# Relative attention: value product in quarters, corner bias added by VectorE, probabilities scaled by GpSimd

### What is the reference?

```python
rel_idx = jnp.arange(L)[:, None] - jnp.arange(L)[None, :] + (L - 1)
rpe = rel_emb[:, rel_idx]
rpe_q = rpe[:hf // 2]
rpe_k = rpe[hf // 2:hf]
rpe_v = rpe[hf:]
logits = (jnp.einsum('bhdi,bhdj->bhij', q, k) + jnp.einsum('bhdi,dij->bhij', q, rpe_k)
          + jnp.einsum('bhdi,dij->bhij', k, rpe_q))
attn = jax.nn.softmax(logits, axis=3).astype(jnp.float32)
wv = jnp.einsum('bhij,bhdj->bhdi', attn, v)
wve = jnp.einsum('bhij,dij->bhdi', attn, rpe_v)
out = (wv + wve).transpose((0, 3, 1, 2)).reshape(bs, L, C)
```

### What was edited?

The value and position products are formed in four column pieces of 187 (the third begins at 373, the last at 559) on 32 output rows each, the output tile is 128 x 187, and its store is four transfers to a scratch tensor of another layout. The corner bias is added to the scores in PSUM by VectorE ahead of the maximum. The scaling by the reciprocal of the sum moves from VectorE to GpSimd.

```diff
...
 SKEW_ROW = BANK + P
+QUARTER = (L + 3) // 4
+QUARTERS = (0, QUARTER, HALF, HALF + QUARTER - 1)
 
...
         relv_pad = [a.sb(f"relv_pad{i}", [P, SKEW_TILES, 2 * HD]) for i in range(2)]
-        o_sb = a.sb("o_sb", [4 * HD, HALF])
+        o_sb = a.sb("o_sb", [P, QUARTER])
         nmax = [a.sb(f"nmax{i}", [P, TILES]) for i in range(2)]
...
                     if old is not None:
-                        sp.wait_ge(s_full, old.n * T + NS)
+                        sp.wait_ge(biased, old.n * NS + NS)
                     for t in range(NS):
...
                     sp.wait_ge(o_copied, old.turn + 1)
-                    for half in range(2):
-                        sp.dma_start(scratch["rel_out"][bass.ds(old.turn, 1), :, half, :].squeeze(0),
-                                     o_sb[half * 2 * HD:(half + 1) * 2 * HD, :]).then_inc(o_stored, 16)
+                    for q, c0 in enumerate(QUARTERS):
+                        c1 = (QUARTERS + (L,))[q + 1]
+                        sp.dma_start(scratch["rel_out"][bass.ds(old.turn, 1), :, c0:c1].squeeze(0),
+                                     o_sb[q * 2 * HD:(q + 1) * 2 * HD, 0:c1 - c0]).then_inc(o_stored, 16)
 
             turns(sp, body)
-            sp.wait_ge(o_stored, PAIRS * 16)
+            sp.wait_ge(o_stored, PAIRS // 2 * 4 * 16)
 
...
                                       v_tok[:, :, bass.ds(now.n * HD, HD)]).then_inc(v_ready, 1)
+                for t in range(T):
+                    pool.wait_ge(rs_ready, now.n * T + t + 1)
+                    apart(pool, passed)
+                    nc.gpsimd.tensor_scalar(probs[now.slot][:, t, 0:L], probs[now.slot][:, t, 0:L],
+                                            rsum[now.slot][:, t:t + 1], None, ALU.mult).then_inc(scaled, 1)
 
...
                     pe.wait_ge(exp_done, now.n * T + t - 1)
-                if t == 0:
-                    pe.wait_ge(bias_in[now.slot], now.turn * (16 * NS) + 16 * NS)
                 for c0, c1 in ((0, BANK), (BANK, L)):
-                    first = max(c0, L - SKEW_W[t]) if t < NS else L
                     mm = nc.tensor.matmul(s_ps[i][:, c0:c1], lhs[now.slot][0:NPART * QD, t * P:(t + 1) * P],
-                                          rhs[now.slot][:, c0:c1], start=True, stop=first >= c1)
-                    if first < c1:
-                        b0 = first - (L - SKEW_W[t])
-                        mm = nc.tensor.matmul(s_ps[i][:, first:c1], K["ident"][:], bias[now.slot][t][:, b0:b0 + c1 - first],
-                                              start=False, stop=True)
+                                          rhs[now.slot][:, c0:c1], start=True, stop=True)
                 mm.then_inc(s_full, 1)
...
                 for j in tiles:
-                    for half in range(2):
-                        nc.tensor.matmul(o_ps[half * 2 * HD:(half + 1) * 2 * HD, 0:HALF], v_pad[old.slot][:, j, :],
-                                         probsT[old.slot][:, j, half * HALF:(half + 1) * HALF],
+                    for q, c0 in enumerate(QUARTERS):
+                        nc.tensor.matmul(o_ps[q * 2 * HD:(q + 1) * 2 * HD, 0:QUARTER], v_pad[old.slot][:, j, :],
+                                         probsT[old.slot][:, j, c0:c0 + QUARTER],
                                          start=(j == 0 and old.slot == 0), stop=False, skip_group_check=True)
...
                 for j in range(NS):
-                    for half in range(2):
-
-                        lo, hi = half * HALF, min((half + 1) * HALF, (NS - j) * P)
+                    for q, lo in enumerate(QUARTERS):
+                        hi = min(lo + QUARTER, (NS - j) * P)
                         if lo < hi:
-                            mm = nc.tensor.matmul(o_ps[half * 2 * HD:(half + 1) * 2 * HD, 0:hi - lo], relv_pad[old.slot][:, j, :],
+                            mm = nc.tensor.matmul(o_ps[q * 2 * HD:(q + 1) * 2 * HD, 0:hi - lo], relv_pad[old.slot][:, j, :],
                                                   shearT[:, j, lo:hi], start=False, stop=(old.slot == 1), skip_group_check=True)
...
                 nc.vector.reciprocal(rsum[now.slot][:, t:t + 1], sums[now.slot][:, t:t + 1]).then_inc(rs_ready, 1)
-                dve.wait_ge(rs_ready, n)
-                nc.vector.tensor_scalar(probs[now.slot][:, t, 0:L], probs[now.slot][:, t, 0:L],
-                                        rsum[now.slot][:, t:t + 1], None, ALU.mult).then_inc(scaled, 1)
 
...
                         dve.wait_ge(s_full, now.n * T + t + 1)
+                        if t < NS:
+                            if t == 0:
+                                dve.wait_ge(bias_in[now.slot], now.turn * (16 * NS) + 16 * NS)
+                            corner = s_ps[t % 2][:, L - SKEW_W[t]:L]
+                            nc.vector.tensor_tensor(corner, corner, bias[now.slot][t][:], ALU.add).then_inc(biased, 1)
+                            dve.wait_ge(biased, now.n * NS + t + 1)
                         if t == 0 and not now.early:
...
                     if not old.early:
-                        dve.wait_ge(o_stored, old.turn * 32)
-                    nc.vector.tensor_copy(o_sb[:], o_ps[0:4 * HD, 0:HALF]).then_inc(o_copied, 1)
+                        dve.wait_ge(o_stored, old.turn * 64)
+                    nc.vector.tensor_copy(o_sb[:], o_ps[:, 0:QUARTER]).then_inc(o_copied, 1)
 
...
         scratch["rel_probs"] = nc.dram_tensor("rel_probs", (2, SKEW_TILES, P, SKEW_ROW), F32, kind="Internal").ap()
-        scratch["rel_out"] = nc.dram_tensor("rel_out", (PAIRS // 2, 2 * HD, 2, HALF), F32, kind="Internal").ap()
+        scratch["rel_out"] = nc.dram_tensor("rel_out", (PAIRS // 2, 2 * HD, L), F32, kind="Internal").ap()
         rel_projection(nc, io, K, scratch, v_tok, rel96, relv)
...
```

More of the change, by code:

```diff
@@ L654, in rel_attention @@
         names = ("r_full", "r_copied", "a_full", "a_copied", "s_full", "max_ready", "exp_done", "rs_ready",
-                 "scaled", "t_full", "v_ready", "o_full", "o_copied", "o_stored", "filled", "passed")
+                 "scaled", "t_full", "v_ready", "o_full", "o_copied", "o_stored", "filled", "passed", "biased")
         (r_full, r_copied, a_full, a_copied, s_full, max_ready, exp_done, rs_ready,
-         scaled, t_full, v_ready, o_full, o_copied, o_stored, filled, passed) = (a.sem(n) for n in names)
+         scaled, t_full, v_ready, o_full, o_copied, o_stored, filled, passed, biased) = (a.sem(n) for n in names)
         NS, T = SKEW_TILES, TILES
@@ L966, in _ @@
             sp.dma_start(cols[:], io["relout_gn"]).then_inc(w_in, 16)
-            sp.dma_start(o[:], scratch["rel_out"].rearrange("(b q) r h c -> (q r) b (h c)", b=B)).then_inc(w_in, 16)
+            sp.dma_start(o[:], scratch["rel_out"].rearrange("(b q) r c -> (q r) b c", b=B)).then_inc(w_in, 16)
         @block.tensor
```

### What did one profiled run look like?

One profiled execution on the slowest core, in us unless ns is written; L12 is line 12 of the kernel. 1 busy time (PEld: TensorE's weight loads), 2 busy tenths in 40 slices (PEclk: granted clock), 3 DMA queues, 4 the chain that ended last, 5 costly groups with the idle time before them and its releaser, 6 DMA issues. The chain is left out here.

```text
span 3337.6 us, 45781 instructions
## 1 busy us (share of the span) xinstructions
PE 2765.1 (83%) x15370; PEld 1785.6 (53%) x15370; DVE 1724.6 (52%) x3615; ACT 1273.8 (38%) x2637; POOL 209.0 (6%) x248
## 2 busy tenths in 40 slices
PE   5399999999479997775888599999859999995793
PEld 3244444444268886442444356666536666663682
DVE  3356556566441633453234377777647677754123
ACT  2145555554212421232422145555415555552241
POOL 0000000000014031000000000000010000001422
PEclk8589999999779998896966699999969999996896
DMA  2344444444131630000100303123033323211571
GB/s 91 107 131 134 137 133 135 137 138 126 56 138 55 204 107 15 2 0 19 32 0 0 124 22 137 69 82 125 1 89 83 77 65 84 62 26 43 170 228 53
DMA packets 165017, 286.66 MB, mean 86 GB/s; under 512 B 44268, under 2 KB 124388, under 8 KB 160756
## 3 DMA queue, kind: packets, MB, share of 16 engines
q1 hardware_dynamic: 151364, 262.71, 25.1%
q0 software_dynamic: 6144, 12.60, 1.3%
q10 hardware_dynamic: 7360, 9.44, 0.9%
HBM read 167.63 MB, written 79.86 MB: 74 GB/s over the span
## 5 line engine op out<-in xcount | busy, mean ns | idle before, releaser
L2893 ACT ACTIVATE lstm_gate<-lstm_g_ps,lstm_bias 128x373 f32<-128x373 f32 x368 | 209.7, 573 | 249.9 <-PE lstm_g_ps L2854 235.6
L930 DVE TENSOR_REDUCE rel_nmax<-rel_s_ps 128x1 f32<-128x746 f32 x192 | 179.2, 933 | 195.4 <-PE rel_s_ps L787 151.2
L3492 DVE TENSOR_REDUCE caus_nmx<-caus_a_ps 128x4 f32<-128x512 f32 (+5 forms) x352 | 215.9, 642 | 106.2 <-PE caus_a_ps L3308 103.5
L894 ACT ACTIVATE rel_probs<-rel_s_ps,rel_nmax 128x746 f32<-128x746 f32 x192 | 169.6, 883 | 253.0 <-DVE rel_nmax L930 150.2
L2854 PE MATMUL lstm_g_ps<-lstm_state,lstm_w 128*128 128x373 f32 x640 | 253.7, 478 | 6.7 <-DVE lstm_state L2976 4.1
L3443 ACT ACTIVATE caus_probsT<-caus_s_ps 128x512 f32<-128x512 f32 (+4 forms) x352 | 189.4, 558 | 149.0 <-PE caus_s_ps L3327 145.5
L2848 PE MATMUL lstm_g_ps<-lstm_xm,lstm_w 128*128 128x373 f32 x512 | 202.3, 477 | 0.0
L3308 PE MATMUL caus_a_ps<-caus_ks,caus_qs 96*128 96x128 f32 (+6 forms) x768 | 180.7, 327 | 10.6 <-DVE caus_nmx L3492 10.4
L3327 PE MATMUL caus_s_ps<-caus_qs,caus_ks 98*128 98x128 f32 (+6 forms) x768 | 186.2, 333 | 0.5 <-ACT caus_probsT L3443 0.4
L798 PE MATMUL rel_t_ps<-tower_ident,rel_probs 128*128 128x128 f32 x1152 | 166.8, 283 | 5.7 <-DVE rel_probsT L693 5.7
L2854 PEld LDWEIGHTS lstm_g_ps<-lstm_state,lstm_w 128*128 128x128 f32 x640 | 121.8, 191 | 86.9 <-DVE lstm_state L2976 4.7
(11 more groups left out here) (481 smaller groups left out, 5191.7 us busy)
## 6 DMA issues: line engine op xcount, KB each, us to landing
lstm_row<-gates SPq DMA_DIRECT2D x16, 1536.0 KB, 13.8
moe_w<-in_moe_w SPq DMA_DIRECT2D x38, 578.0 KB, 3.8
moe_ew<-in_moe_w SPq DMA_DIRECT2D x33, 578.0 KB, 3.8
caus_qs<-caus_xh SPq DMA_DIRECT2D x128, 93.2 KB, 2.1
caus_ks<-caus_xh SPq DMA_DIRECT2D x128, 93.2 KB, 2.1
lstm_row<-gates SPq DMA_DIRECT2D x8, 1152.0 KB, 7.3
moe_x<-moe_xs SPq DMA_DIRECT2D x71, 128.0 KB, 3.7
moe_ys<-moe_yo SPq DMA_DIRECT2D x71, 128.0 KB, 1.7
```

The costliest lines, as they stand in the source:

```text
L894: nc.scalar.activation(probs[now.slot][:, t, 0:L], s_ps[t % 2][:, 0:L], ACT.Exp, bias=nmax[now.slot][:, t:t + 1], accum_out=sums[now.slot] ...
L930: nc.vector.tensor_reduce(nmax[now.slot][:, t:t + 1], s_ps[t % 2][:, 0:L], AX.X, ALU.max, negate=True).then_inc(max_ready, 1)
L2893: nc.scalar.activation(gate[x % 3][g][:], g_ps[n % RING][:, 0:HALF], ACT.Tanh if g == 2 else ACT.Sigmoid, bias=b[:, e, g:g + 1]).then_inc( ...
L3492: nc.vector.tensor_reduce(nmx[0:rows, slot, heads[0]:heads[-1] + 1, t:t + 1], heads_of(bank[0:rows, :], heads, k1 - k0), AX.X, ALU.max, ne ...
```

### How fast was the old version?

| | us |
|---|---|
| median of 3 runs (lowest, highest) | 3345.01 (3342.49, 3347.61) |
| the profiled execution, its own time | 3339.35 |
| span of its trace | 3337.6 |
| busy in 400 to 600 us, within the attention: TensorE | 187.39 |
| VectorE | 121.25 |
| ScalarE | 103.15 |
| GpSimd | 2.67 |

### What was predicted before the run?

TensorE was taken to bound the kernel: 5 us off leaves about 14.8 us, with gaps 17 us per turn against 21.1; 4.1 us less over 32 turns is 130 us, giving 3215 us, range 3120 to 3300.

### Faster or slower?

The kernel now needs 0.84% more time.

The change makes the kernel slower: 3371.23 us median (3369.39 to 3376.14), against 3342.56 us (3340.54 to 3347.61) for the kernel before on the same chip. The ratio is 1.0084, with a 95% interval of 1.0073 to 1.0095, a loss of 28.7 us. From the first exponent of the stage to the last (191 tiles of six to a turn) a turn takes 22.24 us instead of 21.06 us. That is read from the two profiled executions, whose spans (3376.9 and 3337.6 us) lie 39.3 us apart, rather more than the medians do; 1.18 us times 32 turns is 38 us of it, so nearly all of the loss lies in these turns.

The account below looks back on a forecast made before the run.

Parts of the forecast that it names:

- The relief of TensorE: Per turn: corner-bias products off TensorE (4.2 us), value products at best halved (2.35 us); 5 of 6.6 us taken, leaving about 14.8.
- The step of the forecast that failed most: Per turn: from about 14.8 us of TensorE work to a turn of 17 us, expecting more gaps than today's 1.4 us.
- may fall with them: TensorE's clock may fall with the gaps; one of two turns before was granted 0.92 instead of 1.00; no time assigned.
- GpSimd's scaling: Six scalings of 746 columns per turn on GpSimd, 0.8 to 1.5 us each, 5 to 9 us per turn, lengthening the chain.
- The forecast's way to be slower: GpSimd's scaling takes 3 us or more, transposes and copies wait, turn 24 us, about 3435 us; chance of slower 0.10.
- the best case: Value products on TensorE, 4.7 us per turn, spread over four column groups instead of two: at best halved, 2.35 us.
- VectorE's sum: Per turn VectorE loses the scaling (3.7 us), gains four adds out of PSUM (about 1.9 us), and stands near 11 us.

### Why was the prediction wrong?

The forecast was 3215 us, 130 us faster; the kernel measured 3371.23 us, 28.7 us slower than before (ratio 1.0084, 1.0073 to 1.0095). The relief of TensorE was judged rightly. Two costs were missed that together exceed it: a clock that fell to half, and a scaling on GpSimd that took longer than its estimate.

**The main cause is TensorE's clock.** With the change TensorE waits where it did not before: 2.73 to 3.19 us for a scaling in one turn, 1.38 to 1.66 us for a load in the next, where the kernel before had no wait of 1 us (400 to 600 us). Around such waits its granted clock drops from 1.00 to 0.50, and it stays there for about half of the time (0.76 on average in this stretch; 0.98 before). With nothing changed but 20 spare transposes per turn, whose results are not used, put into these two waits, the clock was 0.99 and the kernel took 3269.18 us, 104 us better than without them (each against the kernel before run beside it). With the scaling back on VectorE the same filling won 75 us. The step of the forecast that failed most is its last: it went from 14.8 us of TensorE work to 17 us per turn, which leaves 2.2 us for all gaps and for the clock. It named the clock, which "may fall with them", but gave it no price; the filling alone shortened the turn by 3.5 us, from 22.24 to 18.75 us.

**The other cost is GpSimd's scaling, a term of the sum that was sized too small.** The forecast priced the scaling of 746 columns at 0.8 to 1.5 us, from a copy of 768 columns that took 826 ns. It takes 2156 ns. TensorE's transposes wait for it, and with them the next scores. With the scaling alone put back on VectorE the changed kernel took 3315.43 us, 29.4 us faster than before instead of 28.7 us slower: 58 us. In the kernel before, the same move alone cost 67 us. With TensorE's waits filled the scaling still costs 28.5 us (3269.18 against 3239.83 us, each against the kernel before run beside it). The loss takes both costs: without either one of them the kernel is faster than before, by 75.7 us with the waits filled, by 29.4 us with the scaling on VectorE. The forecast's way to be slower, a scaling of 3 us or more for which every tile's transposes wait, had the chain right; 2.16 us was enough, because the clock fell as well.

**The relief of TensorE was right, even cautious.** TensorE was forecast to go from 19.8 us of busy time per turn to 14.8 us. With the waits filled, it was busy for 170.47 of 200 us, which is 16.0 us of a turn of 18.75 us; about 2.5 us of that are the spare transposes (8 took 1.04 us and 12 took 1.53 us), leaving about 13.5 us. At the clock it was granted, the changed kernel took 155.91 / 200 x 22.24 = 17.3 us for the same work. The difference, 3.8 us per turn or some 120 us in 32 turns, agrees with the 104 us that the filling gave back.

**The quarters give most of what was hoped.** At nearly full clock the value products of six tiles took 6 x 0.46 = 2.8 us per turn, against 6 x 0.79 = 4.7 us in halves; the forecast had 2.35 us as the best case. The lines are of the kernel with filled waits and of the kernel before, from 200 to 600 us; a tile has 8 and 4 instructions:

```profile
L832 PE MATMUL rel_o_ps<-rel_probsT,rel_v_pad 128*32 128x187 f32 x1024 | 59.0, 333 | 0.0
```

```profile
L825 PE MATMUL rel_o_ps<-rel_probsT,rel_v_pad 128*32 128x373 f32 x448 | 88.3, 502 | 0.0
```

**VectorE's sum held.** The four corner adds took 2.0 us per turn (forecast 1.9), and the engine stood near 11 us (100.41 of 200 us, which is 11.2 us of a turn).

**With both costs out, a turn came near 17 us.** With the scaling on VectorE and the waits filled, a turn took 17.77 us and the kernel 3239.83 us, 104 us faster than before, where 130 us were forecast. From the measured loss of 28.7 us to there it is 133 us: 58 us by the scaling and then 75 us by the filling, or, in the other order, 104 us by the filling and then 28.5 us by the scaling. The two costs overlap by about 30 us, which no run divides between them; in either order the clock has the larger part.

The Trainium skill, in "TensorE: Matmul & The Clock Gate", Part 1, states that this clock has two states, 2.4 and 1.2 GHz, and that activity is what releases the throttle. The traces agree on both: in single microseconds the granted clock is 1.00 or 0.50 outside the transitions, and spare work brought the mean clock from 0.76 to 0.99.

What stays open: the quarters and the corner adds were not run apart, the filling was not tried in the kernel before (its clock of 0.98 in this stretch leaves it little to win), and it was not tried to remove the waits themselves instead of filling them. Why the clock stays low for some 13 us while TensorE is busy most of that time is not explained by these runs.

### What carries over to other kernels?

Here work taken off a TensorE that bound the kernel became waiting time, and a wait of 2.91 us went with some 13 us at half clock. So read the granted clock beside the busy time, and ask where the new waits will fall. The sign of it is a busy time that falls less than the work does: 17.3 us per turn here, for work that took about 13.5 us at full clock. Where a wait cannot be removed, spare work in it is worth a trial. Price an operation on another engine by a row of the same kind of operation there, for the copy (826 ns) was no stand-in for the scaling (2156 ns), and count its length in the chain, even when the engine has time to spare.

### What did the runs show of the hardware?

GpSimd scaled 256 columns in 922 ns and 746 in 2156 ns, so each further column took 1234 / 490 = 2.5 ns; VectorE needed 609 ns for the 746. The Trainium skill, in "GPSIMD Engine Reference", section 4.1, calls GpSimd roughly line-rate for elementwise operations with one input. For this scaling, which multiplies one tensor by one number for each of its rows, the measured times disagree: it took 3.5 times as long as on VectorE.

Spare work made the kernel faster, and more of it made it faster still: with the scaling on VectorE, 0, 12 and 20 spare transposes per turn gave 3315, 3289 and 3240 us at clocks of 0.81, 0.90 and 1.00 (400 to 600 us).
